# Part rows of the first selection in four buffers of their own, issued two groups ahead

## The edit

In the first pass the part rows get four buffers of their own, `edge_part` (PR = 4), with a semaphore each. Groups 0 and 1 are issued ahead of the loop; in round g the edge rows and shifts of g + 3 are issued first and then the part rows of g + 2. The later passes keep `part_row`; their semaphore counts start one pass later.

```diff
+        used[0] = GB * T * K // 2
+        edge_part = [carve(128, [GB, T * K], U8) for _ in range(PR)]
...
+        s_erow = [sem(f"edge_part_rows_loaded{s}") for s in range(PR)]
...
+                def load_edge_parts(g):
+                    sp.wait_ge(s_gdram[g % 2], 16 * (g // 2 + 1))
+                    wait_past(sp, s_sel, GB * (g - PR + 1))
+                    sp.dma_start(edge_part[g % PR].rearrange("p a b -> p (a b)"),
+                                 part_dram[1 - d][g * GB:(g + 1) * GB, :].rearrange("t n -> (t n)")
+                                 .unsqueeze(0).to_broadcast([P, GB * T * K])).then_inc(s_erow[g % PR], 16)
+
                 if q == 0:
+                    load_edge_parts(0)
+                    load_edge_parts(1)
                     for g in range(GROUPS):
-                        sp.wait_ge(s_gdram[g % 2], 16 * (g // 2 + 1))
-                        wait_past(sp, s_sel, GB * (g - 1))
-                        load_parts(g // 2, g % 2)
                         if g + 3 < GROUPS:
                             load_rows(g + 3)
+                        if g + 2 < GROUPS:
+                            load_edge_parts(g + 2)
...
-                    if c % GB == 0:
-                        dve.wait_ge(s_prow[c // GB], i * 16 + (q * PAIRS + 1) * 16)
+                    part_of_batch = part_row[c // GB][:, c % GB, :]
+                    if kind == "edge":
+                        part_of_batch = edge_part[t // GB % PR][:, c % GB, :]
+                        if c % GB == 0:
+                            dve.wait_ge(s_erow[t // GB % PR], 16 * (t // (GB * PR) + 1))
+                    elif c % GB == 0:
+                        dve.wait_ge(s_prow[c // GB], i * 16 + ((q - 1) * PAIRS + 1) * 16)
```

More of the change, by code:

```diff
@@ L43 @@
 QB = 7
+PR = 4
 LAG = 4
@@ L1229, in selector @@
                     if kind == "plain":
-                        m = v.tensor_tensor(SEL[c % GB], part_row[c // GB][:, c % GB, :], here_p.to_broadcast([128, T * K]), ALU.is_equal)
+                        m = v.tensor_tensor(SEL[c % GB], part_of_batch, here_p.to_broadcast([128, T * K]), ALU.is_equal)
                     else:
-                        m = v.tensor_scalar(SEL[c % GB], part_row[c // GB][:, c % GB, :], here[:, 0:1], None, ALU.is_equal)
+                        m = v.tensor_scalar(SEL[c % GB], part_of_batch, here[:, 0:1], None, ALU.is_equal)
                     m.then_inc(s_sel, 1)
```

## What the kernel has to compute

```python
x = ln(x + (1 + eps) * x + segment_sum(relu(x[src] + edge_attr), dst))      # the edge layer
x = ln(x + two rounds of segment_sum(w[:, None] * x[c], r))                 # w = dinv[r] * dinv[c]
x = ln(x + conv2(relu(conv1(x))))   # conv: segment_sum(x[src], dst) @ w_rel + x @ w_root + b
x = ln(x + relu(segment_sum(edge_weight[:, None] * (x @ w)[src], dst) + b))
```

## Where the time went without the edit

| | us |
|---|---|
| median of three runs | 8579.29 (8573.34 to 8597.21) |
| span of the profiled execution | 8586.9 |
| first selection, first selector to last (2508.6 to about 3450) | 941 |
| DVE busy from 2508.6 to 3437 | 555.65 |
| sums of the first pass (3462 to 4089) | 627 |

### One profiled run, no edit

How to read it: one execution, slowest core, us unless ns; L and a number is a source line. 1 busy time by engine, 2 the same in 40 slices (tenths; PEclk the granted TensorE clock), 3 DMA queues, 4 the chain that set the end, 5 groups by cost and what they waited for, 6 DMA issues and landing times. The chain is left out here.

```text
span 8586.9 us, 220516 instructions
## 1 busy us (share of the span) xinstructions
PE 6442.4 (75%) x65965; PEld 5307.0 (62%) x65965; DVE 6964.6 (81%) x11424; ACT 4628.0 (54%) x13918; POOL 5235.2 (61%) x6131
## 2 busy tenths in 40 slices
PE   8998989999954444999567766766677667677777
PEld 8875666666644444899455655655566546666666
DVE  6666666666655655999989999999898999899996
ACT  0266666666655555544893099119903990399900
POOL 0277777777754444433676577657755776488863
PEclk9966555555555555555779988987799789855597
DMA  9577778763346666444799899979997999566695
GB/s 364 94 221 212 209 208 220 213 184 92 92 136 231 228 232 228 131 122 108 265 335 343 311 323 336 347 260 336 336 347 258 336 335 353 205 230 231 228 340 192
DMA packets 1102379, 2097.87 MB, mean 244 GB/s; under 512 B 392650, under 2 KB 570826, under 8 KB 1101610
## 3 DMA queue, kind: packets, MB, share of 16 engines
q1 hardware_dynamic: 774326, 1166.49, 45.0%
q0 software_dynamic: 224928, 663.45, 20.2%
q10 hardware_dynamic: 102612, 261.44, 9.2%
HBM read 1162.29 MB, written 928.60 MB: 243 GB/s over the span
## 5 line engine op out<-in xcount | busy, mean ns | idle before, releaser
L507 POOL DMA_INDIRECT messages_in_parts<-WORK,goal x1850 | 2001.8, 1082 | 724.0 <-issue 417.4
L483 POOL DMA_INDIRECT edge_rows<-WORK x1664 | 1610.3, 968 | 869.0 <-issue 471.6
L1230 DVE TENSOR_TENSOR WORK<-WORK,psum 128x1024 bf16<-128x1024 uint8 x1480 | 1694.6, 1213 | 178.5 <-DMA WORK<-parts_by_slot 156.0
L692 ACT CAST WORK<-psum 128x432 bf16<-128x432 f32 (+1 forms) x4440 | 1736.9, 566 | 153.5 <-PE psum L938 145.2
L938 PE MATMUL psum<-BIG,WORK 128*128 x11840 | 1245.0, 266 | 760.1 <-DVE WORK L1230 696.5
L532 POOL TENSOR_TENSOR BIG<-BIG,WORK 128x48 f32 x2220 | 1196.1, 539 | 989.7 <-ACT WORK L708 389.3
L938 PEld LDWEIGHTS psum<-BIG,WORK 128*128 128x128 bf16 x11840 | 956.3, 116 | 1048.5 <-issue 1044.0
L1032 DVE TENSOR_TENSOR WORK<-lane_k,slot_part 128x1024 bf16<-128x1024 bf16 x2220 | 1549.0, 730 | 3.9 <-PE psum L938 3.9
L966 PE MATMUL psum<-WORK 128*128 128x144 bf16 x14800 | 1261.1, 236 | 334.6 <-DVE WORK L1032 273.3
L944 PE MATMUL psum<-BIG,WORK 128*128 x17760 | 938.1, 215 | 720.2 <-DVE WORK L1232 700.2
L966 PEld LDWEIGHTS psum<-WORK 128*128 128x128 bf16 x14800 | 1101.7, 147 | 494.3 <-issue 385.2
(11 more groups left out here) (183 smaller groups left out, 9964.1 us busy)
## 6 DMA issues: line engine op xcount, KB each, us to landing
WORK<-messages_in_parts SPq DMA_DIRECT2D x1850, 288.0 KB, 4.5
WORK<-parts_by_slot SPq DMA_DIRECT2D x444, 640.0 KB
messages_in_parts<-BIG ACTq DMA_DIRECT2D x37, 2880.0 KB
WORK<-blocks_by_edge SPq DMA_DIRECT2D x416, 256.0 KB
edge_rows<-BIG ACTq DMA_DIRECT2D x1, 76960.0 KB, 243.1
BIG<-edge_rows SPq DMA_DIRECT2D x74, 1040.0 KB
BIG<-whole_messages SPq DMA_DIRECT2D x370, 193.5 KB, 2.4
whole_messages<-BIG ACTq DMA_DIRECT2D x37, 1920.0 KB
```

Source lines behind the costliest of these rows:

```text
L483: pool.indirect_dma_start(rows_dram, bass.IndirectOffsetOnAxis(ap=at_stage[g][:, j:j + 1], axis=0), row_buf[g][:, j, :], None).then_inc(s_ ...
L507: pool.indirect_dma_start(unit_dram, bass.IndirectOffsetOnAxis(ap=goal[1 - d][:, t:t + 1], axis=0), msg[c].rearrange("p k f -> p (k f)"), ...
L692: act.copy(msg[c][:, 3 * b:3 * b + w, :].rearrange("p k f -> p (k f)"), spread_bank(c, 3 * b)[:, 0:w * W3]).then_inc(s_staged[b], 1)
L1230: m = v.tensor_tensor(SEL[c % GB], part_row[c // GB][:, c % GB, :], here_p.to_broadcast([128, T * K]), ALU.is_equal)
```

## On the chip

Faster: a run takes 2.4% less time than it did.

| | us |
|---|---|
| before, median of 4 runs | 8579.08 |
| after, median of 4 runs | 8389.66 (8348.01 to 8425.80) |
| ratio | 0.9758, 95% interval 0.973 to 0.9785 |
| profiled execution of after, span | 8346.3 |

The change saves 189 us by the medians, 2.2% (2.4% by the ratio in the table); 225 us were predicted, and 8354 us against 8390 measured. Of the 241 us between the two spans, 205 are gained up to the end of the first selection.

A forecast was written before the change was run, and what follows sets the result against it. It took late part rows, then a loop over two groups, as the bound: (8.5 + 10.25)/2 = 9.4, plus 0.1 queueing, 9.5 us a group; 72 × (12.62 − 9.5) = 225 us off 8579 gives 8354 us, range 8300 to 8460.

The forecast's parts named there:

- The removed wait: First selection: DVE's wait for part rows, 374 us, falls to near 10; at most 372 us go.
- The buffers cost and give nothing: First selection: the four part buffers cost no instruction, lying over areas this stage does not use.
- The loop over two groups is what is late next: First selection: rows landing, ACT's write, SP's issue of parts and rows two groups on; 9.4 us a group, bounds 8.9 to 10.3.
- its two signs of being wrong: SP's queue showing long waits for ACT's write with rows issued well behind the last form, or a later stage moving.
- The term that was mis-sized: First selection: SP's issue of parts and rows to landing of the last byte, 9.55 to 11.7 us, mean 10.25.
- The other half of the loop: First selection: from landing of rows g+2 to SP's issue of parts g+2 and rows g+4, about 8.5 us.
- The selectors: DVE's selectors in the first selection: mean between 0.75 and 0.94 us, so DVE's own work is 7.8 to 8.75 us a group.
- DMA or DVE as the only bound: Rival, first selection: DMA or DVE bounds, not the loop; 8.7 to 8.9 us a group, 8305 us; 17%.
- The longer loop: Rival, first selection: slow landings or a write waiting in a fuller queue; 10.3 to 11.6 us a group, 8470 us; 20%.
- The write that eats all: Rival: SP stands for ACT's write ahead of the rows, landing 10.3 us after issue; period passes 12.62, 8606 us; 3%.
- Hidden parts: Rival, first selection: parts late but hidden, DVE waiting equally for the rows; no change, 8579 us; 3%.
- My floor of the DMA engines: First selection: work of all 16 DMA engines, 8.7 us a group by share times period, 8.9 by bytes.

The follow-up runs named there:

- old_place: Changed kernel with its four part buffers, but part rows of g+1 issued behind edge rows g+3, as before the change; 8609.84 us, one run.
- two_buffers: Changed kernel's new order with two part buffers (PR = 2) in place of four; 8430.37 us, ratio 0.9807 to the kernel before.
- write_late: Changed kernel with ACT's write of the part numbers one batch later, fifth in place of fourth; 8434.74 us, one run, period 10.63 us.
- five_rows: Changed kernel with five row and shift buffers in place of four, and two part buffers; 8341.12 us, ratio 0.969 to the kernel before.
- five_early: Five row and shift buffers, two part buffers, and ACT's part-number write two batches earlier than the changed kernel; 8294.62 us, ratio 0.9641 to the kernel before.
- write_early: Changed kernel with ACT's write of the part numbers at a group's second batch, not fourth; 8373.99 us, ratio 0.9739 to the kernel before.
- after_again: The changed kernel run again unchanged, for its spread; 8414.30 us, ratio 0.9799 to the kernel before, profiled span 8427.5 us.

## Review

### Why the prediction was right, and where it was off

- *The removed wait.* Right: 374 us fell to 7.3, and all that the change gains is in this stage.
- *The buffers cost and give nothing.* Right that they cost nothing; `old_place` and `two_buffers` show that they give nothing either.
- *The loop over two groups is what is late next.* Right in its steps and its place: SP stands for the write (607 us), then rows go out, then ACT, PE and DVE wait for them. That the steps add up to two periods shows nothing, as they must. What shows the loop is that its links are tight: SP issues when the write lands, ACT stands for the rows in 57 of some 70 rounds, a later write lengthens the period (`write_late`), and `five_rows`, which stretches the loop over three groups, shortens it. What the prediction had only as a rival is that the write's landing is not a step of its own size but hangs on the loads ahead of it. And one of its two signs of being wrong came, if mildly: SP's queue does show the long wait for the write, with rows issued 1.25 us behind the last form on average. The forecast had these two within a few tenths of a microsecond of each other.
- *The term that was mis-sized.* From the batch's issue to the landing of its last byte I took 10.25 us, the mean of before. It measured 0.6 + 11.0 = 11.6 us (11.5 by the completion events). Of the difference 0.4 us is a wrong mean (10.6 us before, next point) and the rest is growth. Before, one batch was in flight and the queue ran empty behind it; after, with a period of 10.2, the next batch is issued while the last is still landing. The 0.1 us that I added for queueing should have been near 0.5. The other half of the loop measured 8.9 us in place of 8.5. Together 20.45 and not 18.75 us, 10.2 and not 9.4 (9.5) us a group.
- *Two misreadings.* I divided by 73 periods: the earlier trace rows called 3429.87 the first selector of the last group, but it is that of the 72nd (two groups follow, without a wait). The period before was 12.98 by that and 13.05 by the row issues, not 12.62. It went into the sum twice: 12.98 also makes the landing 12.98 − 2.37 = 10.6 us and the loop (8.5 + 10.6)/2 + 0.1 = 9.65, and 72 × (12.98 − 9.65) is 240 us. So the wrong count hid some 15 us of a miss that would have been about 40, which is luck. And the write's 3.9 us came from two later, single writes to the same tensor; the list of DMA issues gives no landing for the 74 small ones. In the kernel before these took 4.8 to 7.7 us, mean 5.7, by their completion events; in the changed kernel 1.2 to 7.0 us, mean 4.3. That the 4.3 is near the 3.9 is luck too: it is a mean of writes made in the middle of SP's loads and writes made when these are nearly through.
- *The selectors.* Their mean over the stage is 0.764 us (0.753 before, 0.774 in `five_early`), so the 0.94 us of the stage's end did not become the rule, and DVE's own floor stays near 7.8 us.
- *The rivals.* DMA or DVE as the only bound: no (10.2 us, not 8.7 to 8.9), though the loop's batch took about 1 us longer at a share of 0.91 than at 0.69. The longer loop (10.3 to 11.6): the measured 10.2 lies just below its edge, and what it named is in the trace, landings that grow and a write that waits in a fuller queue; its counter-argument, that the 3.9 us write had been made in the loaded part, was wrong. The write that eats all: its landing would have to be over 10 us and was 4.3. Hidden parts: no, and the time fell.
- *My floor of the DMA engines* (8.7 to 8.9 us, and 9.3 in the experiments' expectations) was share times period. That is not fixed work: it is 9.0 us before (0.69 × 13.05), 9.3 after, 9.1 in `five_rows` and 8.7 in `five_early`, at 229, 292, 321 and 351 GB/s. (A share of 1.02 cannot be a share of busy time in the strict sense, so the figure is no exact measure of how full the engines are.)

Open is where in the DMA engines the small write spends its time, and whether it would land sooner if SP's batch were cut into smaller loads; no run changes that.

### What to carry to other kernels

Where a load is late, look first at what stands ahead of it in its queue: here the order of two loads in one queue was worth 190 us and two more buffers nothing. Moving the load to another queue took 0.7 (ACT) and 1.7 us (POOL) of the 2.8 us a group away again, by a later issue in both and by a slower load in one. When a load is moved behind a fresh wait, write down every loop that it closes and over how many groups it goes; here one more buffer on the rows paid 0.9 us a group, and the loop through the parts was then the next bound. And a landing time is measured on the transfer itself, where it stands: 3.9 us from two single writes stood for 5.7 us before and for anything from 1.2 to 7.0 after.

### What the runs showed of the hardware that was not expected

- The landing time of a small write followed its distance from the loads just issued on another queue: 6.7 us within 2 us of them (`write_early`), 5.3 us at 2 to 4.5 us and 2.7 us beyond 6 us (changed kernel).
- Which clock PE is granted at the end of the last three passes differs between executions of one kernel. The multiplication by the weights (L894) took 270 ns a matmul in one profile and 405 in the other, after the same work (L978, 234 ns, in both); the granted clock was 1.00 (2.4 GHz) from 6364 to 6395 us and 0.50 (1.2 GHz) from 6364 to 6423. Each such end is worth 25 to 28 us (871.2 and 896.5 us for one pass). In the first profile of the changed kernel none was slow, in `after_again` all three, and these two executions lie 81 us apart, about three times 27. In the profile of before one was slow, the last: 28 of the 36 us between the profiles that the first selection does not explain. What decides it these runs do not show.
- The selectors of 0.94 us that the end of the old stage showed did not spread: with DVE busy 0.92 of the time in `five_early` their mean was 0.77 us.
- The DMA engines moved 351 GB/s in `five_early`, with the mix of loads that gave 292 in the changed kernel.
